# Attention block and sparse FFN on one core: equal depth in the experts' down products, and two reorderings around the router

## The diff under test

Three parts. The second matmul of an expert's down product is 128 deep: `Wd` gets 64 rows of zeros in DRAM and is loaded whole, and its stationary operand `h_rest` has 64 partitions that GpSimd sets to zero once. `h_rest` moves to another place. The counts of the third part go ahead of the third up product of the first shared block, and on VectorE `weights`, `sums_of` and `places_of` of that part ahead of `shared_second(0)`. `tile_tables` is cut in three, with `shared_first(5)`, `shared_second(5)` and `shared_result(4)` between the pieces.

```diff
--- before.py
+++ after.py
@@ -187,7 +187,8 @@
         spare_at = spare_at.bitcast(I32)
         xs_col, hs0, hs1, gs0, gs1 = views(scores_in[:, :], (2, 4, D), (2, 4, P), (2, 2, P), (4, P), (4, P))
         w_cur, = views(attn[:, 2 * CH * QH:], (4, KC, 2 * F))
-        x_col, act_g, h_col = views(scores_in[:, :], (4, D), (4, D), (4, FC, P))
+        x_col, act_g, h_first = views(scores_in[:, :], (4, D), (4, D), (4, P))
+        h_rest, = views(attn[:, 2 * CH * QH - 4 * P:2 * CH * QH], (4, P))
         x_row, y_out = views(VS[:, :, :, :].rearrange("p b h d -> p (b h d)"), (4, ROW), (4, D)) if False else (
             views(VS[:, :, :, :].rearrange("p b h d -> p (b h d)"), (4, ROW))[0], VR[:, :, :, :].rearrange("p b g d -> p (b g) d").rearrange(
                 "p (k q) d -> p k (q d)", k=4))
@@ -302,6 +303,7 @@
         y_st = [sem(f"y_st{i}") for i in range(4)]
         out_set = sem("out_set")
         spare_in = sem("spare_in")
+        h_zero = sem("h_zero")
 
         def gate_bank(k):
 
@@ -373,8 +375,8 @@
             sp.wait_ge(kt_rd, len(halves))
             for k in range(KC):
                 sp.dma_start(wgu_sb[:, k], wgu[k * P:(k + 1) * P]).then_inc(w_in, 16)
-            for k, rows in enumerate((slice(0, P), slice(P, F))):
-                sp.dma_start(wd_sb[0:rows.stop - rows.start, k], wd[rows]).then_inc(w_in, 16)
+            for k in range(FC):
+                sp.dma_start(wd_sb[:, k], wd[k * P:(k + 1) * P]).then_inc(w_in, 16)
             def load_shared(a):
 
                 if a == 2:
@@ -521,6 +523,8 @@
             for j in range(2 * PT):
                 pool.wait_ge(pv_ready, min(UNITS, UNITS - 4 + j // 3))
                 scattered(1, j)
+            pool.wait_ge(bias_done, PIECES)
+            pool.memset(h_rest[P // 2:P], 0.0).then_inc(h_zero, 1)
             pool.wait_ge(placed, 3)
             pool.wait_ge(x2_ready, 3 * PP)
             for j in range(2 * PT):
@@ -1054,9 +1058,9 @@
             turned_out(LATE - 1)
             for k, m in enumerate(late):
                 out_project(m, late_bank[k]).then_inc(l_y, 1)
+            counts(2, bankQ)
             shared_up(0, 2)
             routed_out(LATE - 1)
-            counts(2, bankQ)
             shared_up(1, 0)
             shared_up(1, 1)
             shared_down(0)
@@ -1106,9 +1110,8 @@
                         if k >= 2 or not isinstance(a, int) or a >= 1:
                             pe.wait_ge(f_yd[kind], 4 * a + (k - 1))
                         for c in range(FC):
-                            rows = slice(0, P // (c + 1))
-                            rhs = wd_sb[rows, c, ds(e_, 1), :].rearrange("p o d -> p (o d)")
-                            last = pe.matmul(down_bank(k), h_col[rows, k, c], rhs, start=(c == 0), stop=(c == FC - 1))
+                            rhs = wd_sb[:, c, ds(e_, 1), :].rearrange("p o d -> p (o d)")
+                            last = pe.matmul(down_bank(k), (h_first, h_rest)[c][:, k], rhs, start=(c == 0), stop=(c == FC - 1))
                         last.then_inc(f_y[kind], 1)
 
                     tiles_ = of_four(a, tiles)
@@ -1141,6 +1144,7 @@
             shared_down(QUADS - 1)
             pe.wait_ge(w_in, 16 * (KC + FC))
             pe.wait_ge(routed, 1)
+            pe.wait_ge(h_zero, 1)
             transposes(0, 0)
             transposes(0, 1)
             quads(pe, SLOTS, ffn("e", SLOTS))
@@ -1494,7 +1498,7 @@
                 link(dve.tensor_copy(padded, n_i))
                 dve.tensor_copy(spare_at, carry).then_inc(spares, 1)
 
-            def tile_tables():
+            def tile_experts():
 
                 a_, b_ = padded, sums[:, 0]
                 for n_, step_ in enumerate((1, 2, 4)):
@@ -1508,10 +1512,16 @@
                 link(dve.tensor_scalar(step_h[:, E - 1:E], half[:, E - 1:E], -1.0, None, ALU.mult))
                 link(dve.tensor_tensor(wide_h, wide, step_h.unsqueeze(1).to_broadcast([P, SLOTS, E]), ALU.mult))
                 link(dve.tensor_reduce(of_half, wide_h, AX, ALU.add))
+
+            def tile_starts():
+
                 link(dve.tensor_scalar(of_half, of_half, half[:, 0:1], None, ALU.add))
                 link(dve.tensor_tensor(wide, wide, padded.unsqueeze(1).to_broadcast([P, SLOTS, E]), ALU.mult))
                 link(dve.tensor_reduce(behind, wide, AX, ALU.add))
                 link(dve.tensor_tensor(behind, tstart, behind, ALU.subtract))
+
+            def tile_gates():
+
                 for k in range(2):
                     last = dve.tensor_scalar(flags[:, k], behind, float(P * (k + 1)), 16.0, ALU.is_lt, ALU.mult)
                 link(last)
@@ -1550,8 +1560,8 @@
                     def inner(k):
                         dve.wait_ge(f_si[kind], 4 * a + (k + 1))
                         half = P // 2
-                        dve.tensor_tensor(h_col[:, k, 0], act_g[:, k, 0:P], gate_bank(k)[:, 2 * P:3 * P], ALU.mult)
-                        dve.tensor_tensor(h_col[0:half, k, 1], act_g[0:half, k, P:2 * P], gate_bank(k)[half:P, P:2 * P], ALU.mult).then_inc(f_h[kind], 1)
+                        dve.tensor_tensor(h_first[:, k], act_g[:, k, 0:P], gate_bank(k)[:, 2 * P:3 * P], ALU.mult)
+                        dve.tensor_tensor(h_rest[0:half, k], act_g[0:half, k, P:2 * P], gate_bank(k)[half:P, P:2 * P], ALU.mult).then_inc(f_h[kind], 1)
 
                     def result(k):
                         dve.wait_ge(f_y[kind], 4 * a + (k + 1))
@@ -1609,10 +1619,10 @@
             best(1)
             taken(1)
             counted(2)
+            weights(2)
+            sums_of(2, bankQ)
+            places_of(2)
             shared_second(0)
-            sums_of(2, bankQ)
-            weights(2)
-            places_of(2)
             moments(0, LATE)
             moments(1, LATE + 1)
             shared_first(1)
@@ -1642,8 +1652,13 @@
             spare_rows()
             shared_result(3)
             shared_second(4)
-            tile_tables()
-            for a in range(5, QUADS):
+            tile_experts()
+            shared_first(5)
+            tile_starts()
+            shared_second(5)
+            shared_result(4)
+            tile_gates()
+            for a in range(6, QUADS):
                 shared_first(a)
                 shared_result(a - 1)
                 shared_second(a)
@@ -1683,7 +1698,8 @@
     gates, ups = g["L0_ffn_Wg"], g["L0_ffn_Wu"]
     cat = np.concatenate([gates[:, :, :P], gates[:, :, P:], ups[:, :, P:], ups[:, :, :P]], axis=2)
     a["wgu"] = np.ascontiguousarray(cat.transpose(1, 0, 2))
-    a["wd"] = np.ascontiguousarray(g["L0_ffn_Wd"].transpose(1, 0, 2))
+    a["wd"] = np.zeros((FC * P, E, D), np.float32)
+    a["wd"][:F] = g["L0_ffn_Wd"].transpose(1, 0, 2)
     gate, up, down = g["L0_ffn_Wg_s"], g["L0_ffn_Wu_s"], g["L0_ffn_Wd_s"]
     a["wgu_s"] = np.ascontiguousarray(np.concatenate([gate[:, :P], up[:, :P], gate[:, P:], up[:, P:]], axis=1))
     a["wd_s"] = np.ascontiguousarray(np.stack([down[:P], np.concatenate([down[P:], down[P:]])], axis=1))
```

## The program it belongs to

```python
x = x + cross_attention(layernorm(x), ctx)          # x: 4 x 1024 x 256
h = layernorm(x)
scores = sigmoid(h @ W_gate_router)                 # 8 experts
_, sel = top_k(scores + expert_bias, 2)             # two experts of each token
w = scores[sel] / sum(scores[sel])
shared = silu(h @ Wg_s) * (h @ Wu_s) @ Wd_s         # width 192
routed = silu(h @ Wg[e]) * (h @ Wu[e]) @ Wd[e]      # width 192, e in sel
x = x + shared + sum over the two e of w * routed   # all in float32
```

## The kernel as it stood

| what | measured |
|---|---|
| median of 3 runs | 553.67 us |
| the profiled execution, its span | 553.16 us, 551.3 us |
| busy: PE, DVE, ACT, POOL | 498.7, 317.8, 301.9, 212.5 us |
| granted TensorE clock, 400 to 500 us | 1.00 |
| granted TensorE clock, 310 to 330 us | 0.82 and 0.84 in the two tens of us |
| first transposes of the slots, on the chain | 340.72 us |
| rounds of four slots start, on the chain | 442.55, 453.71, 464.88 us |
| last down product ends | 537.15 us |
| rows of the first slots asked for by SyncE | 334.59 us |
| VectorE makes the slot table | 305.39 to 316.10 us |
| DMA share, 400 to 500 us | 0.58 to 0.60 |

### Profiler output for the unedited kernel

How to read it: one execution, slowest core, us unless ns; L and a number is a source line. 1 busy time by engine, 2 the same in 40 slices (tenths; PEclk the granted TensorE clock), 3 DMA queues, 4 the chain that set the end, 5 groups by cost and what they waited for, 6 DMA issues and landing times.

```text
span 551.3 us, 12053 instructions
## 1 busy us (share of the span) xinstructions
PE 498.7 (90%) x3324; PEld 301.9 (55%) x3325; DVE 317.8 (58%) x965; ACT 301.9 (55%) x544; POOL 212.5 (39%) x185
## 2 busy tenths in 40 slices
PE   4967899999899888889989798999999999999991
PEld 2852344444444443335545345777777778777870
DVE  3895466766877676547746833454544454444440
ACT  0577888878777767573340113555455545554440
POOL 4112311211112742144235550445555456545653
PEclk9999999999999989899999979999999999999996
DMA  7949401111111211035164555554566457655553
GB/s 225 351 164 363 96 19 40 58 58 39 39 40 49 108 58 40 30 134 162 51 229 154 191 179 168 96 98 77 87 108 108 74 86 108 109 90 86 90 84 39
DMA packets 43639, 60.47 MB, mean 110 GB/s; under 512 B 6512, under 2 KB 34672, under 8 KB 42992
## 3 DMA queue, kind: packets, MB, share of 16 engines
q1 hardware_dynamic: 28704, 36.92, 21.9%
q0 software_dynamic: 14896, 23.08, 21.6%
HBM read 33.77 MB, written 29.39 MB: 115 GB/s over the span
## 4 chain that ended last, share of the span: by engine, by line
PE 64%; DVE 12%; ACT 12%; issue 6%; DMA 3%; SPq 1%; POOLq 1%; POOL 0%; DVEq 0%; ACTq 0%
PE bankS L1111 13%; PE bankS L1101 9%; ACT attn L638 7%; PE bankS L1029 6%; PE bankV L935 5%; PE bankR L1101 5%; PE bankQ L1101 4%; PE bankR L791 4%; PE bankV L939 2%; PE bankV L1085 2%; PE bankD L1085 2%; DVE rec L1331 2%; PE bankQ L791 1%; PE bankS L1047 1%; PE bankS L1044 1%
## 5 line engine op out<-in xcount | busy, mean ns | idle before, releaser
L549 POOL DMA_INDIRECT out<-VR,attn x71 | 109.6, 1544 | 105.0 <-DMA out<-VR,attn 52.9
L494 POOL DMA_INDIRECT sorted_rows<-XR,route x64 | 63.4, 991 | 86.2 <-DMA sorted_rows<-XR,route 23.3
L638 ACT ACTIVATE attn<-bankS,bias 128x512 f32<-128x512 f32 x128 | 81.1, 681 | 11.5 <-PE bankS L907 11.2
L1111 PE MATMUL bankS<-experts,scores_in 128*128 (+1 forms) x284 | 86.9, 405 | 0.0
L751 ACT ACTIVATE attn<-experts 128x768 f32 x72 | 60.5, 842 | 21.6 <-issue 20.6
L935 PE MATMUL bankV<-attn,VS 128*32 128x512 f32 x256 | 62.2, 607 | 5.1 <-DVE OTT L1333 5.0
L937 PE MATMUL bankD<-attn,ON 128*32 128x512 f32 x256 | 62.2, 608 | 0.0
L1111 PEld LDWEIGHTS bankS<-experts,scores_in 128*128 128x128 f32 (+1 forms) x284 | 42.4, 188 | 24.2 <-issue 24.2
L470 POOL DMA_DIRECT2D x_in<-in_xT x13 | 9.6, 735 | 114.1 <-PE bankQ L791 113.1
L1101 PE MATMUL bankS<-scores_in,attn 128*128 128x128 f32 x432 | 53.0, 279 | 0.2 <-ACT scores_in L745 0.2
L1101 PEld LDWEIGHTS bankS<-scores_in,attn 128*128 128x128 f32 x432 | 49.6, 192 | 6.1 <-issue 5.3
(11 more groups left out here) (269 smaller groups left out, 908.6 us busy)
## 6 DMA issues: line engine op xcount, KB each, us to landing
VS<-sorted_rows SPq DMA_DIRECT2D x72, 130.0 KB, 2.8
x_cols<-X2T SPq DMA_DIRECT2D x16, 256.0 KB, 2.1
out<-X SPq DMA_DIRECT2D x8, 512.0 KB, 4.6
x_in<-in_xT POOLq DMA_DIRECT2D x15, 256.0 KB, 4.0
scores_in<-x_cols SPq DMA_DIRECT2D x14, 256.0 KB, 3.5
experts<-in_wgu SPq DMA_DIRECT2D x2, 1536.0 KB, 10.4
X<-in_x SPq DMA_DIRECT2D x1, 2048.0 KB, 17.8
X<-in_x SPq DMA_DIRECT2D x1, 1280.0 KB, 10.9
```

The source lines that it names most:

```text
L494: pool.indirect_dma_start(sorted_rows.rearrange("s p r -> (s p) r"), bass.IndirectOffsetOnAxis(ap=index, axis=0), rows, None, bounds_check ...
L549: pool.indirect_dma_start(out, bass.IndirectOffsetOnAxis(ap=dest[:, i:i + 1], axis=0), y_out[:, i % 4], None, bounds_check=B * N + SPARE - ...
L638: act.activation(Pb[:, u % 2, c, :], bankS[:, c % GH, :], ACT.Exp, bias=bias[:, b, GH * g + c:GH * g + c + 1] if c < GH else biasR[:, b, g ...
L1111: last = pe.matmul(down_bank(k), h_col[rows, k, c], rhs, start=(c == 0), stop=(c == FC - 1))
```

## Measured

Run time went down by 2.7%.

The changed kernel took 538.06 us (median of 4 runs, 535.39 to 539.25), the kernel before 553.27 us beside it (4 runs). The ratio is 0.9728, with a 95% interval of 0.967 to 0.9786: faster by 2.7%. The forecast was 525 us, range 518 to 534, so the gain was about half of what was expected.

A forecast was written before the change was run, and what follows sets the result against it. The prediction took TensorE to bound the expert slots, at 11.16 us a round of four. It summed 553.7 - 27 (slots) - 4 (reorderings) + 2 (GpSimd) = 524.7 us and predicted 525 us, range 518 to 534.

The forecast's parts named there:

- 27 us gained by TensorE in the slots: Expert slots: each slot gets 0.39 us cheaper on TensorE, and 69 slots give back 27 us.
- 2 us lost there because GpSimd comes close: Expert slots: at 2.4 us a slot GpSimd has little left, so 2 us are taken off the gain.
- 4 us gained by the reorderings: Shared blocks and start of the slots: earlier counts and the slot table cut in three together gain 4 us.
- The 64 rows of zeros cost nothing: Down products: the second matmul streams the same 256 columns at either depth, so its zeros cost no time.
- the full price of a way in and a way out: Down product in a slot: switching depth costs 0.20 us in and 0.19 us back; without it a round takes about 9.6 us.
- the hold-up in shared block six: Shared block six: the slot table makes four records take 3.78 us instead of 1.93; cut in three, about 6 us.
- scatters to `sorted_rows` that start some 3 us earlier: Ahead of the slots: earlier counts let the scatters start some 3 us earlier, part of it lost to waits for landings.
- The way to a slower kernel, a lower clock over the slots: Slots: a fuller TensorE is granted clock 0.82, a round takes 11.7 us, the kernel 559 us; chance of slower 0.02.
- The 0.82 that the prediction reckoned with: Granted clock seen between 310 and 320 us, assumed over the slots in the case of a slower kernel.

## Review

### Why the prediction was right in its main mechanism and wrong in its size

**What failed.** The forecast of 525 us was the sum of three terms: 27 us gained by TensorE in the slots, 2 us lost there because GpSimd comes close, and 4 us gained by the reorderings. All three were mis-sized, each to the hopeful side. TensorE gained 1.24 us a round, which is 21.7 us; the other engines cost 6.65 us; and the reorderings gained nothing, as the stretch ahead of the slots became 1.6 us longer.

**The main cause.** The gain comes from the equal depth of the two matmuls of a down product, and from nothing else in the change. With the depth change alone the kernel took 536.46 us, a ratio of 0.9744 (0.971 to 0.9777) to the kernel before; with the two reorderings alone it took 552.59 us, a ratio of 1.0017; the whole change has 0.9728. A 64-deep matmul between 128-deep ones cost TensorE 0.19 us on the way in and 0.15 to 0.19 us on the way out. Without the switches a down product takes 0.87 us instead of 1.06, and a round of four slots 9.92 us instead of 11.16. The weight loads show the switches too. A slot before, into the 64-deep matmul and out of it:

```profile
458.29 0.29 PEld L1111 LDWEIGHTS bankS<-experts,scores_in 64*128 64x128 f32 x2 [0.33 <-issue]
458.92 1.42 PEld L1101 LDWEIGHTS bankR<-scores_in,attn 128*128 128x128 f32 x12 [0.33 <-issue]
```

After, in a shared block, which still changes depth, and in a slot:

```profile
305.88 0.30 PEld L1048 LDWEIGHTS bankS<-wds_sb,scores_in 128*128 128x128 f32 x2 [0.33 <-issue]
...
407.87 0.41 PEld L1114 LDWEIGHTS bankS<-experts,attn 128*128 128x128 f32 x2
```

The Trainium skill, TensorEngine Tiling (Array Packing), section Key Properties, says that changing the tiling mode, and not merely the tile, drains the TensorE. The trace fits that: the tile goes from 128*128 to 64*128 and back, with 0.33 us of idle ahead of the weight load each time, and the idle is gone where the depths are equal. `h_rest` also moved to another place, and no run moved it alone; but the idle stands in the shared blocks of both kernels, where nothing was moved. The 64 rows of zeros cost nothing, as the prediction said: the 0.87 us of a down product are two pairs of records of 0.43 us, which is what a pair of 128-deep ones took in the shared blocks.

**The round was taken 0.3 us too short.** The prediction took the full price of a way in and a way out, 0.39 us, off each of the four slots of a round and came to 9.6 us. Two of the four ways out of a down product are to transposes, which gained 0.15 us each (0.59 to 0.44). The one at the start of a round gained nothing: its 24 records took 2.88 us before and 2.92 us after, against 2.68 us for two pieces of twelve at 1.34. I read this as a pause at the turn of the loop, behind which the switch had been hidden. The reading rests on the last round, which stands outside the loop. From the timeline of PE after, a round of the loop and the last one:

```profile
403.53 2.94 PE L1105 MATMUL bankS<-scores_in,attn 128*128 128x128 f32 x24
406.31 1.50 PE L1105 MATMUL bankQ<-scores_in,attn 128*128 128x128 f32 x12
...
516.76 2.84 PE L1105 MATMUL bankS<-scores_in,attn 128*128 128x128 f32 x24
519.44 1.50 PE L1105 MATMUL bankQ<-scores_in,attn 128*128 128x128 f32 x12
```

From start to start it is 2.78 us in the loop, with 0.15 us of nothing ahead of it, and 2.68 us in the last round, with nothing ahead. The kernel before has the switch in its last round as well, and there, on the chain of waits, the same piece takes as long as in the loop:

```profile
531.86 2.87 PE bankS L1101 x24
```

So outside the loop equal depth gave back 0.19 us (2.87 to 2.68), and inside it nothing. No run took the loop away. From the first to the last scatter of 71 slots there are 17.5 rounds, and over these the 0.32 us a round are 5.6 us.

**The slack of the other engines was taken too large.** The prediction saw that GpSimd came close and took off 2 us. From first to last scatter the slots took 180.25 us, and 17.5 rounds of 9.92 us are 173.6: 6.65 us went to waits. About 5.0 us of it lie in TensorE's rounds (sixteen of them took 163.7 us from start to start, from 353.08 to 516.76 us, where 9.92 us each make 158.7), most of the rest in scatters that were still behind at the end. Two kinds of wait feed each other. The scatters wait where the slots of two experts may touch the same tokens. VectorE can't write the fifth result before the first of its four buffers has landed, so it stands still too, and frees the row tiles late, so that TensorE gets its rows late. The chain of such an event after, from the timelines of POOL, DVE and PE:

```profile
425.52 1.54 POOL L553 DMA_INDIRECT out<-VR,attn  x1 [0.41 <-DVE VR L1573]
431.04 1.54 POOL L553 DMA_INDIRECT out<-VR,attn  x1 [3.98 <-issue]
436.23 1.54 POOL L553 DMA_INDIRECT out<-VR,attn  x1 [3.65 <-DVE VR L1573]
...
440.39 0.42 DVE L1573 TENSOR_TENSOR VR<-bankS,attn 128x256 f32<-128x256 f32 x1 [1.61 <-DMA out<-VR,attn]
...
444.56 0.42 DVE L1573 TENSOR_TENSOR VR<-bankS,attn 128x256 f32<-128x256 f32 x1 [1.89 <-DMA out<-VR,attn]
...
454.28 0.66 PE L1089 MATMUL bankD<-id,VS 128*128 128x128 f32 x4 [1.07 <-DMA VS<-sorted_rows]
```

The scatters start 5.52 and 5.19 us apart where two collide. The row at 436.23 us names VectorE, but the result of that slot had been written from 428.94 us on; it was the landing of the scatter before, at 434.7 us, that came late. TensorE feels it 23 us later, by way of the copies that VectorE makes out of the row tiles and the row loads that wait for these. With rows of its own for each slot and no waits for collisions (the sum into `out` left out), the slots took 177.43 us; with the row tiles freed ahead of a result on VectorE, 178.36 us; with both, 174.00 us and 531.89 us in all, so that nearly all of the 6.65 us is these two. The kernel with both has no wait of TensorE left between its first and last scatter. The same rows of its own in the kernel before changed nothing (552.31 us, ratio 1.0016): the slower TensorE had hidden them.

**The reorderings were taken for 4 us and are worth nothing.** The prediction was right that cutting the slot table, which VectorE makes between shared blocks, takes away the hold-up in shared block six, and that the slots can't begin before their rows. It counted on scatters to `sorted_rows` that start some 3 us earlier, and with them the rows of the first slots. The third part's first scatter to `sorted_rows` did move, from 15.8 to 11.5 us behind the first up product of the shared blocks, and the fourth part's from 48.7 to 45.3 us. The last one did not: 76.6 us before, 76.9 us after. From the timeline of POOL after, with the waits ahead of the fourth part's later groups of four:

```profile
298.42 0.97 POOL L496 DMA_INDIRECT sorted_rows<-XR,route  x1 [5.43 <-DVE route L1432]
...
309.55 0.97 POOL L496 DMA_INDIRECT sorted_rows<-XR,route  x1 [6.33 <-DMA sorted_rows<-XR,route]
...
318.57 0.97 POOL L496 DMA_INDIRECT sorted_rows<-XR,route  x1 [4.22 <-issue]
...
326.22 0.97 POOL L496 DMA_INDIRECT sorted_rows<-XR,route  x1 [2.84 <-DMA sorted_rows<-XR,route]
```

The kernel before, in the same places:

```profile
310.87 0.97 POOL L494 DMA_INDIRECT sorted_rows<-XR,route  x1 [3.72 <-DMA sorted_rows<-XR,route]
...
318.27 0.97 POOL L494 DMA_INDIRECT sorted_rows<-XR,route  x1 [2.52 <-DMA sorted_rows<-XR,route]
...
326.40 0.97 POOL L494 DMA_INDIRECT sorted_rows<-XR,route  x1 [3.33 <-DMA sorted_rows<-XR,route]
```

The waits for landings grew from 9.6 to 13.4 us and ate the earlier start. What made the landings slower (the stores of `out` or the fill of spare rows that ran beside them) no run tried. In these lengths the first transposes of the slots still began 3.2 us earlier than before (83.8 us behind the first up product instead of 87.1), as TensorE had been busy with shared blocks until then and now had only the rows to wait for. But it stood idle for 5.22 us ahead of them and 1.22 us ahead of the next ones, its granted clock fell from 1.00 to 0.50 (1.2 GHz) until 346 us, and it did its first 24 records in 5.35 us where it had needed 2.94 us. 2.6 us of the 3.2 us were gone when these 24 records began, and they took 2.4 us more. The prediction took the end of the slow stretch in block six as a gain, and didn't see that the same idle time, and a slow stretch with it, would come back ahead of the slots. In the changed kernel the first scatter of the slots comes 96.85 us behind the first up product, before 95.25 us; the five kernels with the reorderings lie between 95.18 and 96.89 us there, the three without between 94.61 and 95.25 us.

**The sum.** In the profiled spans the change gained 13.9 us where 29 us were forecast. Of the difference of 15.1 us, 9.8 us lie in the slots (170.4 us forecast, 180.25 us measured) and 5.6 us ahead of them (4 us forecast as gain, 1.6 us measured as loss); attention and the tail, of which nothing was forecast, gained 0.3 us together. The way to a slower kernel, a lower clock over the slots, didn't come about: the granted clock was 1.00 there. The 0.82 that the prediction reckoned with was itself a mean: before, in steps of 1 us, the clock was 1.00 up to 316 us and 0.50 from 317 to 323 us, behind TensorE's 3 us of idle.

### What to carry to other kernels

Where short matmuls of different depth alternate, compare the same matmul behind an equal and behind an unequal one; each switch cost 0.15 to 0.19 us here, and rows of zeros that make the depths equal cost no time on TensorE here. A cost seen once is not saved at every place where it stands: look for a pause of its own kind beneath it, as at the turn of a loop. And when the bounding engine gets 11% faster, follow each buffer once around (who frees it, who asks for the next load, when that lands) and hold the loop's slack against the new pace: here two loops that cost nothing at 11.16 us a round cost 6 us at 9.92 us.

### What the runs showed that was not expected

Two waits may cost more together than apart: taking away the collisions gained 2.8 us of the slots, freeing the tiles early 1.9 us, and both together 6.25 us. That is one profiled execution of each, and two kernels with the same slots code differ by 0.9 us, so the surplus of 1.5 us is a hint and not shown. An idle stretch of TensorE ahead of a stage was paid twice: 6.4 us of waiting for rows were followed by 24 records that took 2.4 us longer, at a granted clock of 0.50. It was so with and without the change of depth (5.35 and 5.46 us). In the five kernels that had stood idle for 4.2 to 5.4 us at a stretch there, these records took 4.48 to 5.46 us, in the three that had not 2.92 to 2.94 us.
